# A two-layer graph attention kernel: the filler products of the first stage are left out

## The chip, the cores and the metric

The kernel runs on one core of one Trainium2 chip. The metric is the device time of one execution in microseconds (us). Before the change the median of 3 runs is 1088.02 us (1085.83 to 1091.85).

## The reference

The input is x (2048 nodes x 512 features, f32) and adj, a 2048 x 2048 matrix of zeros and ones. Two residual blocks follow each other:

```
h = max(layernorm(x), 0);  x = x + L0(h, adj)
h = max(layernorm(x), 0);  x = x + L1(h, adj)

L0: seq = h @ W_seq, 16 heads of 32
    scores[i,j] = leaky_relu(seq_i . a1 + seq_j . a2, 0.2), masked by adj, softmax over j
    elu((attn @ seq) @ W_out + b_out)
L1: the same attention with 8 heads of 64, elu, then an MLP 512 -> 256 -> 128 -> 256 -> 512
```

## The kernel before

The program is five stages, one after the other: `first_transform` (line 693), `attention` for layer 0, `middle` (line 1054), `attention` for layer 1 and `mlp`. Each stage is a `nc.Block()` with one instruction stream per engine, written out by hand and tied together by semaphores. All engines meet at the end of a stage.

The first stage handles 16 tiles of 128 nodes. For each tile t: SyncE loads x (`load_x`) and a megabyte of the adjacency matrix (`load_adj`); VectorE takes the layer norm statistics (`stats_of`), GpSimd the inverse root, VectorE normalises (`normal`); TensorE transposes the tile by four transposes through the identity matrix (`turn`, line 977, its instructions at L982); ScalarE takes the high part of the transposed tile out of PSUM (`high`, L809) and VectorE the low part (`low`, L888); then TensorE multiplies by the weights (`product`, line 985). A product is 24 matmuls of 272 columns in `split_scored` (L686, L687, L689): high by high, high by low and low by high, over four slices of 128 features and two halves of the columns. In between ScalarE and VectorE turn the adjacency numbers into a byte mask (`to_mask`, L823 and L896).

The weights need work before the first product. TensorE multiplies the transposed W_seq by the attention vectors, 16 f32 matmuls that are 32 columns wide with a full 128x128 stationary operand each (L1026, each recorded as two instructions). ScalarE copies the sum as its high part (`wa_high`, L851), then takes `high(1)`, then the last two of the four weight slices (`w_part`, L842). VectorE forms the low parts behind it (L940, `low(1)`, `w_rest`, L929). `product(0)` waits for `wa_low`, for all four `w_low` and for `low_ready`.

Filler products are f32 matmuls of the identity matrix by itself, written into a PSUM bank that nobody reads (`keep_warm`, line 656, its matmuls at L660; each is recorded as two instructions, with a weight load each). The first stage has 26 of them: 10 at its head, as soon as the identity matrix is made, 4 behind `turn(0)`, and 12 behind `turn(1)`, ahead of `product(0)`. They stand in TensorE's one stream, so what follows them in the code is issued after them. The next stage begins with 20 fillers of its own (L567), and later stages have some too.

From there on TensorE's stream is `turn(s)`, `product(s - 1)` for s = 2 to 15, with the counting of empty rows and the turning of scores after every fourth product, as the printed code shows.

Of the kernel before, what the change touches and what calls it, by code (L numbers as in the profile page):

```python
# [34 lines left out]
def rows(it, n=P):  # L35

    return slice(it * n, (it + 1) * n) if isinstance(it, int) else bass.ds(it * n, n)
# [618 lines left out]
def keep_warm(nc, to, ident, count):  # L656


    for _ in range(count):
        nc.tensor.matmul(to[:, 0:P], ident[:, :], ident[:, :], start=True, stop=True)  # L660


def turn_scores(nc, to, sc, g, ident):


    per = P // SC
    return nc.tensor.transpose(to[:, rows(g)], sc[:, per * g:per * g + per, :].rearrange("p t c -> p (t c)"), ident[:, :])


def spread_row(nc, to, s_rows, g, ident):  # L670


    for l in range(P // SC):
        last = nc.tensor.matmul(to[:, rows(l)], ident[:, l * SC:l * SC + 1].to_broadcast([P, P]), s_rows[:, rows(g)],
                                start=True, stop=True)
    return last


def split_scored(nc, out, left, w_parts):


    n = len(left)
    for kt in range(n):
        lh, ll = left[kt]
        for q in range(2):
            nc.tensor.matmul(out[:, q, 0:WQ], lh, w_parts[0][:, kt, q, :], start=(kt == 0), stop=False)  # L686
            nc.tensor.matmul(out[:, q, 0:WQ], lh, w_parts[1][:, kt, q, :], start=False, stop=False)  # L687
        for q in range(2):
            last = nc.tensor.matmul(out[:, q, 0:WQ], ll, w_parts[0][:, kt, q, :], start=False, stop=(kt == n - 1))  # L689
    return last  # L690


def first_transform(nc, tag, x_dram, adj_t, w_dram, wt_dram, a_dram, v, mask, e_col, w, wt, a_blk, w_parts, xs, adj, acc, e_row,
# [59 lines left out]
    def out_banks(b):  # L753

        return ps[:, 2 + 2 * b:4 + 2 * b, :]

    with nc.Block() as block:

        @block.sync
        def _(sp):  # L760
            def load_x(t):
                if t >= 4:
                    sp.wait_ge(xn_ready, t - 3)
                sp.dma_start(xs[:, t % 4, :], x_dram[rows(t), :]).then_inc(x_loaded[t % 4], 16)

            def load_adj(u):
                if u >= 4:
                    wait_masked(sp, u - 4)
                sp.dma_start(adj[:, u % 4, :, :].rearrange("p a i -> p (a i)"), adj_t[u]).then_inc(adj_loaded[u % 4], 16)

            load_x(0)
            load_x(1)
            for k in range(2):
                sp.dma_start(w[:, 2 * k:2 * k + 2, :], w_dram[2 * P * k:2 * P * (k + 1), :].rearrange("(a p) f -> p a f", p=P)
                             ).then_inc(w_loaded[k], 16)
            load_x(2)
            load_adj(0)
            load_x(3)
            for u in range(1, NT):
                load_adj(u)  # L780
                if u + 3 < NT:
                    load_x(u + 3)
# [192 lines left out]
        @block.tensor  # L975
        def _(pe):
            def turn(t):
                pe.wait_ge(xn_ready, t + 1)
                if t >= 2:
                    pe.wait_ge(low_ready, t - 1)  # L980
                for kt in range(KT):
                    last = nc.tensor.transpose(ps[:, t % 2, rows(kt)], xn[:, t % 2, rows(kt)], ident[:, :])  # L982
                last.then_inc(turned, 1)

            def product(t):
                if t == 0:
                    pe.wait_ge(wa_low, 1)
                    pe.wait_ge(w_low, KT)
                pe.wait_ge(low_ready, t + 1)
                if t >= 2:  # L990
                    pe.wait_ge(v_out, t - 1)
                    pe.wait_ge(s_out, t - 1)
                split_scored(nc, out_banks(t % 2), [(h_parts[0][:, t % 2, kt, :], h_parts[1][:, t % 2, kt, :])
                                                    for kt in range(KT)], w_parts).then_inc(summed, 1)

            def count(b):
                pe.wait_ge(joined, 2 * b + 2)
                if b:
                    pe.wait_ge(row_out, b)
                for a in range(4):  # L1000
                    last = nc.tensor.matmul(ps[:, 6, :], ones8[:, :].bitcast(fp8), acc[:, 8 + a, :].bitcast(fp8),
                                            start=(a == 0), stop=(a == 3))
                last.then_inc(counted, 1)

            def turn_rows(n):
                pe.wait_ge(parted, 2 * n + 2)
                if n:
                    pe.wait_ge(rows_out, n)
                turn_scores(nc, ps[:, 7, :], sc, n, ident).then_inc(rows_turned, 1)

            def spread(n):
                pe.wait_ge(rows_out, n + 1)
                pe.wait_ge(e_ready, n + 1)
                if n:
                    pe.wait_ge(row_out, n)
                spread_row(nc, ps[:, 6, :], s_rows, n, ident).then_inc(row_spread, 1)

            pe.wait_ge(const, 3)
            keep_warm(nc, ps[:, 6, :], ident, 10)
            pe.wait_ge(const, 6)  # L1020
            turn(0)
            keep_warm(nc, ps[:, 6, :], ident, 4)
            pe.wait_ge(wa_loaded, 32)
            for k in range(KT):
                for f in range(KT):
                    last = nc.tensor.matmul(ps[:, 7, SC * f:SC * f + SC], wt[:, k, rows(f)], a_blk[:, k, :],  # L1026
                                            start=(k == 0 and f == 0), stop=(k == KT - 1 and f == KT - 1))
            last.then_inc(wa_summed, 1)
            turn(1)
            keep_warm(nc, ps[:, 6, :], ident, 12)  # L1030
            for s in range(1, NT + 1):
                if 2 <= s < NT:
                    turn(s)
                if s == NT:
                    count(3)
                product(s - 1)
                if s >= 5 and s % 4 == 1:
                    turn_rows(s // 4 - 1)
                    count(s // 4 - 1)
                if s >= 6 and s % 4 == 2:  # L1040
                    spread(s // 4 - 1)
            turn_rows(3)
            pe.wait_ge(e_ready, 4)
            for t in range(NT):
                last = nc.tensor.matmul(ps[:, 0, t:t + 1], e_row[:, rows(t)].bitcast(fp8), one_hot[:, :],
                                        start=(t == 0), stop=(t == NT - 1))
            last.then_inc(e_turned, 1)
            pe.wait_ge(top_ready, 1)
            nc.tensor.matmul(ps[:, 1, 0:P], top[:, 0:1].to_broadcast([P, P]), ident[:, :], start=True,
                             stop=True).then_inc(top_spread, 1)  # L1050
            spread(3)
# [676 lines left out]
```

## Time and profile before

| | |
|---|---|
| median of 3 runs | 1088.02 us (1085.83 to 1091.85) |
| the profiled execution, its own time | 1084.15 us |
| its span, first to last instruction | 1082.0 us |
| mean granted TensorE clock | 0.994 |
| TensorE busy | 1047.3 us (97%) |
| VectorE busy | 937.7 us (87%) |
| ScalarE busy | 803.1 us (74%) |
| first product starts at | 17.63 us |
| next stage's first instruction on TensorE at | 90.11 us |

A busy engine is one that has an instruction in flight; the records of consecutive matmuls overlap, so the pace of a group is read from its first start to the next group's start and not from the duration of one. The granted clock is the share of 2.4 GHz: 1.00 is 2.4 GHz, 0.50 is 1.2 GHz.

### The profile page before, as it was taken

What the parts mean: (1) busy time and instruction counts of PE and PEld (TensorE: products, weight loads), DVE (VectorE), ACT (ScalarE), POOL (GpSimd) and SP (SyncE); (2) the same over time, 40 slices, a digit from 0 to 9 for tenths busy, and PEclk for the clock granted to TensorE, in tenths of its full rate; (3) what the DMA queues carried; (4) which work ended last, traced back from release to release, by engine and by line L of the source; (5) the groups of instructions that cost most, each with busy time, mean ns of one, the idle gap of its engine ahead of it and who ended that gap; (6) DMA issues with size and microseconds to landing.
All of it is one profiled execution on the core that took longest, in us unless ns stands there. A gap on an engine that the chain in (4) does not pass through costs nothing. (4 is left out here: it accounts for less than half of the span.)

```text
span 1082.0 us, 32103 instructions
## 1 busy us (share of the span) xinstructions
PE 1047.3 (97%) x14146; PEld 1017.8 (94%) x14146; DVE 937.7 (87%) x1115; ACT 803.1 (74%) x735; POOL 85.9 (8%) x108
## 2 busy tenths in 40 slices
PE   8998999999999999999899989999999999999797
PEld 8888999999999999999799889999999999999685
DVE  4878999999999999997977669889898898986666
ACT  4667999999999999993333379596696966962553
POOL 1110011111111111100022310000000000000000
PEclk9998999999999999999999999999999999999999
DMA  9844111111111111101222111010100001000412
GB/s 364 320 174 164 41 41 42 42 41 41 42 58 63 42 41 41 41 3 32 88 88 71 48 43 40 2 40 2 41 33 9 40 1 41 26 16 21 156 59 98
DMA packets 20799, 70.19 MB, mean 65 GB/s; under 512 B 1856, under 2 KB 2496, under 8 KB 15680
## 3 DMA queue, kind: packets, MB, share of 16 engines
q1 hardware_dynamic: 20000, 67.12, 17.0%
q8 instruction: 112, 1.84, 0.7%
q10 hardware_dynamic: 672, 1.11, 0.3%
q14 instruction: 15, 0.12, 0.0%
HBM read 59.64 MB, written 8.59 MB: 63 GB/s over the span
## 5 line engine op out<-in xcount | busy, mean ns | idle before, releaser
L627 PE MATMUL ps<-a0parts,a0t_buf 128*128 128x99 bf16 (+1 forms) x4096 | 402.0, 213 | 2.6 <-DVE sums L418 0.9
L269 ACT ACTIVATE a0t_buf<-s,a0shift 128x2048 int8<-128x2048 f32 x207 | 393.7, 1989 | 2.7 <-ACT a0shift L252 2.5
L627 PEld LDWEIGHTS ps<-a0parts,a0t_buf 128*128 128x128 fp8e4 x4096 | 379.1, 96 | 4.5 <-issue 4.5
L627 PE MATMUL ps<-a1parts,a1t_buf 128*128 128x195 bf16 x2048 | 361.9, 250 | 0.3 <-issue 0.3
L628 PE MATMUL ps<-a1parts,a1u_buf 128*128 128x195 bf16 x2048 | 361.9, 249 | 0.0
L628 PE MATMUL ps<-a0parts,a0u_buf 128*128 128x99 bf16 x3584 | 332.2, 207 | 0.0
L628 PEld LDWEIGHTS ps<-a0parts,a0u_buf 128*128 128x128 fp8e4 x3584 | 329.9, 96 | 0.0
L269 ACT ACTIVATE a1t_buf<-s,a1shift 128x1024 int8<-128x1024 f32 x253 | 264.7, 1135 | 1.3 <-ACT a1shift L255 1.2
L627 PEld LDWEIGHTS ps<-a1parts,a1t_buf 128*128 128x128 fp8e4 x2048 | 197.0, 96 | 0.4 <-issue 0.4
L628 PEld LDWEIGHTS ps<-a1parts,a1u_buf 128*128 128x128 fp8e4 x2048 | 196.8, 96 | 0.0
L385 DVE TENSOR_TENSOR a0t_buf<-a0t_buf,mask 128x2048 uint16<-128x2048 uint16 x128 | 155.2, 1213 | 1.0 <-DVEq L342 0.2
L418 DVE TENSOR_REDUCE sums<-ps 128x264 f32<-128x792 f32 (+1 forms) x94 | 113.8, 1249 | 40.8 <-PE ps L628 40.6
L399 DVE TENSOR_TENSOR a1u_buf<-a1t_buf,mask 128x2048 uint16<-128x2048 uint16 x64 | 78.4, 1224 | 1.9
L396 DVE TENSOR_SCALAR a0u_buf<-a0t_buf 128x2048 uint16<-128x2048 uint16 x112 | 77.4, 691 | 2.2
L385 DVE TENSOR_TENSOR a1t_buf<-a1t_buf,mask 128x2048 uint16<-128x2048 uint16 x64 | 78.0, 1220 | 0.8 <-ACT a1t_buf L269 0.2
L628 PE MATMUL ps<-a0parts,mask 128*128 128x99 bf16 x512 | 70.9, 207 | 0.0
L243 ACT ACTIVATE sums<-sums 128x1024 f32<-128x1024 f32 (+1 forms) x8 | 8.1, 1007 | 81.1 <-DVE sums L464 81.1
L362 DVE TENSOR_SCALAR a0t_buf<-s,a0shift 128x2048 uint8<-128x2048 f32 x49 | 62.7, 1280 | 0.0
L628 PEld LDWEIGHTS ps<-a0parts,mask 128*128 128x128 fp8e4 x512 | 48.9, 95 | 0.0
L1474 ACT ACTIVATE p_o<-ps,s 128x512 f32<-128x512 f32 (+1 forms) x40 | 24.9, 687 | 24.7 <-PE ps L48 24.7
L298 DVE TENSOR_TENSOR a0parts<-a0parts 128x1056 f32<-128x1056 f32 (+3 forms) x36 | 40.7, 1131 | 0.2
L660 PE MATMUL ps<-ident 128*128 128x128 f32 x214 | 33.8, 326 | 6.5 <-PEq L171 2.4
(191 smaller groups left out, 1327.2 us busy)
## 6 DMA issues: line engine op xcount, KB each, us to landing
s<-s_rows SPq DMA_DIRECT2D x22, 1024.0 KB, 4.7
t_adj<-in_adj_t SPq DMA_DIRECT2D x16, 1024.0 KB, 6.7
t_xs<-in_x SPq DMA_DIRECT2D x16, 256.0 KB, 4.5
m_xs<-in_x SPq DMA_DIRECT2D x16, 256.0 KB, 2.8
x<-m_xs SPq DMA_DIRECT2D x16, 256.0 KB, 2.0
mask<-x SPq DMA_DIRECT2D x4, 1024.0 KB, 9.4
out<-mask SPq DMA_DIRECT2D x8, 512.0 KB, 2.8
t_wt<-in_wt_seq ACTq DMA_DIRECT2D x1, 1024.0 KB, 8.1
```

What stands on the lines that cost most here:

```text
L243: act.activation(sums[:, its, D1 + 1:2 * D1], sums[:, its, 0:D], ACT.Exp).then_inc(exp_ready, 1)
L269: act.activation(t_buf[:, half, jt, :].bitcast(i8), s1[:, b, half * QN:(half + 1) * QN], ACT.Sign if mean is not None else ACT.Identity, b ...
L298: return nc.vector.tensor_tensor(w[:, :, :, c, :], w[:, :, :, c - 1, :], w.bitcast(bf16)[:, :, :, c - 1, 1::2], ALU.subtract)
L362: nc.vector.tensor_scalar(t_buf[:, half, jt, :], s1[:, b, half * QN:(half + 1) * QN], shift[:, 1, b, jt:jt + 1], *how).then_inc(done, 1)
L385: nc.vector.tensor_tensor(t, t, mk, ALU.bitwise_and).then_inc(t_ready, 1)
L396: nc.vector.tensor_scalar(words(u_buf[:, half, at:at + CH, :]), words(t_buf[:, half, jts, :]), 1, 0x4040, ALU.logical_shift_right, ALU.bit ...
L399: nc.vector.tensor_tensor(words(u_buf[:, half, at:at + CH, :]), words(t_buf[:, half, jts, :]), words(mask[:, jts, half * QN:(half + 1) * QN]),
L418: nc.vector.tensor_reduce(sums_of(b)[:, it:it + 4, :].rearrange("p k (m d) -> p k m d", m=2), psum[:, 4 * g * TW:4 * (g + 1) * TW].rearran ...
L627: nc.tensor.matmul(out_t, t_tile, t_values, start=(jt == 0 and first_in_bank), stop=False)
L628: last = nc.tensor.matmul(psum[:, it * TW + W3:it * TW + 2 * W3], others, moving(b, slice(other_values, other_values + 1)), start=False, s ...
L660: nc.tensor.matmul(to[:, 0:P], ident[:, :], ident[:, :], start=True, stop=True)
L1474: act.activation(to[:, h, :], ps[:, BANK[n][h], :], ACT.Relu, bias=bias).then_inc(high[n], 1)
```

## The change

The three calls of `keep_warm` in the first stage's TensorE stream go. The wait for the identity matrix (`const`, 3) stays, and nothing else is moved, added or renumbered.

```
             pe.wait_ge(const, 3)
-            keep_warm(nc, ps[:, 6, :], ident, 10)
             pe.wait_ge(const, 6)
             turn(0)
-            keep_warm(nc, ps[:, 6, :], ident, 4)
             pe.wait_ge(wa_loaded, 32)
             for k in range(KT):
                 for f in range(KT):
                     last = nc.tensor.matmul(ps[:, 7, SC * f:SC * f + SC], wt[:, k, rows(f)], a_blk[:, k, :],
                                             start=(k == 0 and f == 0), stop=(k == KT - 1 and f == KT - 1))
             last.then_inc(wa_summed, 1)
             turn(1)
-            keep_warm(nc, ps[:, 6, :], ident, 12)
             for s in range(1, NT + 1):
                 if 2 <= s < NT:
                     turn(s)
```

## Rows read from the trace of the kernel before

**Rows 1.** The page, part 1: busy us (share of the span) and instructions.
```profile
PE 1047.3 (97%) x14146; PEld 1017.8 (94%) x14146; DVE 937.7 (87%) x1115; ACT 803.1 (74%) x735; POOL 85.9 (8%) x108
```

**Rows 2.** Timeline of the matmuls, 0 to 32 us: start us, us, what.
```profile
1.55 4.64 PE L660 MATMUL ps<-ident 128*128 128x128 f32 x20 [1.55 <-POOL ident L789]
6.32 0.67 PE L982 MATMUL ps<-ident,t_xn 128*128 128x128 f32 x4
6.83 1.06 PE L660 MATMUL ps<-ident 128*128 128x128 f32 x8
9.34 3.76 PE L1026 MATMUL ps<-t_a_blk,t_wt 128*128 128x32 f32 x32 [1.46 <-DMA t_wt<-in_wt_seq]
12.94 0.83 PE L982 MATMUL ps<-ident,t_xn 128*128 128x128 f32 x4
13.55 4.33 PE L660 MATMUL ps<-ident 128*128 128x128 f32 x24
17.63 0.37 PE L686 MATMUL ps<-t_w,t_h 128*128 128x272 f32 x1
...
20.73 0.60 PE L982 MATMUL ps<-ident,t_xn 128*128 128x128 f32 x4
21.09 0.37 PE L686 MATMUL ps<-t_w,t_h 128*128 128x272 f32 x1
...
24.17 0.60 PE L982 MATMUL ps<-ident,t_xn 128*128 128x128 f32 x4
```

**Rows 3.** Timeline of the weight loads in the same stretch.
```profile
1.55 4.34 PEld L660 LDWEIGHTS ps<-ident 128*128 128x128 f32 x20 [1.55 <-POOL ident L789]
...
6.72 0.97 PEld L660 LDWEIGHTS ps<-ident 128*128 128x128 f32 x8
9.34 3.65 PEld L1026 LDWEIGHTS ps<-t_a_blk,t_wt 128*128 128x128 f32 x32 [1.65 <-DMA t_wt<-in_wt_seq]
```

**Rows 4.** Line 1026: count, ns min/median/max, first and last start us.
```profile
L1026 PEld LDWEIGHTS ps<-t_a_blk,t_wt x32: 186/192/192, 9.3 to 12.8; 128*128 128x128 f32 x32
```

**Rows 5.** Line 660 in 1.5:5.5, 6.7:8 and 13.9:16.2 us, same columns.
```profile
L660 PEld LDWEIGHTS ps<-ident x19: 288/333/338, 1.5 to 5.3; 128*128 128x128 f32 x19
...
L660 PEld LDWEIGHTS ps<-ident x8: 190/192/192, 6.7 to 7.5; 128*128 128x128 f32 x8
...
L660 PEld LDWEIGHTS ps<-ident x12: 333/333/333, 13.8 to 16.1; 128*128 128x128 f32 x12
```

**Rows 6.** Windows, TensorE: stretch, length, busy (count), granted clock, DMA share, GB/s.
```profile
1.50:2.50 1.00, 0.95 (x4) 1.00 0.72 126
...
13.00:13.25 0.25, 0.25 (x4) 0.98 1.00 393
13.25:14.00 0.75, 0.75 (x6) 0.50 1.14 448
...
16.60:17.00 0.40, 0.40 (x5) 0.93 1.02 399
```

**Rows 7.** Timeline of ScalarE, the weights' part.
```profile
7.03 0.60 ACT L809 ACTIVATE t_h<-ps 128x512 fp32r<-128x512 f32 x1 [4.07 <-PE ps L982]
9.74 1.15 ACT L842 ACTIVATE t_w<-t_w 128x512 fp32r<-128x512 f32 x2 [2.12 <-DMA t_w<-in_w_seq]
13.14 0.28 ACT L851 ACTIVATE t_w<-ps 128x128 fp32r<-128x128 f32 x1 [2.24 <-PE ps L1026]
13.80 0.60 ACT L809 ACTIVATE t_h<-ps 128x512 fp32r<-128x512 f32 x1 [0.39 <-PE ps L982]
14.29 1.14 ACT L842 ACTIVATE t_w<-t_w 128x512 fp32r<-128x512 f32 x2
```

**Rows 8.** Timeline of VectorE, the weights' last part.
```profile
15.04 1.28 DVE L929 TENSOR_TENSOR t_w<-t_w 128x512 fp32r<-128x512 f32 x2
```

**Rows 9.** Windows over every engine, first stage from its first product on.
```profile
17.63:87.00 69.37, 63.32 (x503) 59.87 (x501) 51.46 (x96) 42.57 (x68) 7.56 (x14) 1.00 0.67 249
```

**Rows 10.** Waits, 0 to 95 us: who waited for whom, total us, times, longest.
```profile
PE ps L667 <- DVE sc L918: 4.5, 4, 1.9
```

**Rows 11.** Waits of the SyncE queue, same stretch.
```profile
SPq L764 <- DVE t_xn L883: 40.9, 12, 9.3
...
SPq L769 <- ACT mask L823: 9.0, 7, 4.5
```

**Rows 12.** Timeline of the matmuls at the next stage's head.
```profile
90.11 7.11 PE L660 MATMUL ps<-ident 128*128 128x128 f32 x40 [1.39 <-PEq L757]
```

**Rows 13.** Windows, TensorE, columns as in rows 6, the same place.
```profile
88.00:89.00 1.00, 0.73 (x6) 0.67 0.00 0
...
91.00:95.00 4.00, 4.00 (x21) 0.50 0.20 37
95.00:95.20 0.20, 0.20 (x3) 0.60 0.00 0
95.20:95.50 0.30, 0.30 (x5) 1.00 1.10 218
```

More of the change, by code:

```diff
@@ L1018, in _ @@
             pe.wait_ge(const, 3)
-            keep_warm(nc, ps[:, 6, :], ident, 10)
             pe.wait_ge(const, 6)
             turn(0)
-            keep_warm(nc, ps[:, 6, :], ident, 4)
             pe.wait_ge(wa_loaded, 32)
@@ L1029, in _ @@
             turn(1)
-            keep_warm(nc, ps[:, 6, :], ident, 12)
             for s in range(1, NT + 1):
```

## The prediction, made before the changed kernel ran

> **What bounds the kernel now.** I read the page's first part first: TensorE has something in flight for 1047 of 1082 us [rows 1], so what delays its stream by one microsecond is likely to delay the end by one. The change touches only the first 18 us, so I then read the timeline of TensorE there [rows 2]. It shows who sets the start of the first product, at 17.63 us: the 24 records of filler end right there, with no idle time between. Behind them nothing else is late: VectorE's last low part of the weights starts at 15.04 and takes 1.28 us, so it ends at 16.32 [rows 8]. The fillers therefore hold the first product by about 1.2 us (a tenth for the semaphore: 16.4 against 17.63).
>
> The chain that leads to 16.32 begins on TensorE. The narrow products of line 1026 start when their DMA lands, at 9.34, and their last record ends at 9.34 + 3.76 = 13.10 [rows 2]. ScalarE starts the copy of their sum at 13.14, waits 0.39 us for the second turn, takes it at 13.80, and copies the last two weight slices from 14.29 to 15.43 [rows 7]; VectorE follows to 16.32 [rows 8]. None of these waits for anything but its predecessor. So there are two clocks to look at: how fast line 1026 runs, and how fast the first product runs.
>
> The third view is the granted clock [rows 6]. It says 1.00 from the start, falls to 0.50 at about 13.25, and is back by about 16.6. The durations contradict its beginning. A weight load of the same filler takes 333 ns (median) from 1.5 to 5.3 us, 192 ns at 6.7, and 333 ns again in the stretch from 13.9 to 16.2, which is granted 0.50 [rows 5]. So the first 20 records ran at the lower level (1.2 GHz) although the column says 1.00, and the higher level (2.4 GHz) came between 5.5 and 6.7 us. What the engine did before it fell at 13.25 also matters: 3.6 us of line 1026, products of only 32 columns. What it did before each rise is the fillers.
>
> The Trainium skill, page "TensorE: Matmul & The Clock Gate", section "What's actually happening", says that the throttled state is the default and activity releases it, which fits the durations and not the column; the same page warns under "Seeing it yourself" that trace events of the clock are unreliable. By this rule the first rival below gets little chance.
>
> **The change part by part.**
>
> Head, 10 fillers (20 records, 1.55 to 6.19) [rows 2]. They lie beside the load of x and its layer norm; the first turn starts at 6.32 when the normalised tile is there. Removing them saves nothing by itself. It takes the cover of the clock: the first turn and line 1026 then run at the lower level. The turn (0.67 us) gets perhaps 0.3 us longer; ScalarE takes it at 7.03 for 0.60 us and is then idle until the weights land at 9.74 [rows 7], so that costs nothing.
>
> Behind the first turn, 4 fillers (8 records, 6.83 to 7.89) [rows 2]. Nothing waits for them either: line 1026 starts at its DMA, 1.46 us after they end. Without both groups line 1026 is preceded only by four transposes.
>
> Line 1026 at the lower level. No row shows it there. Its pace is that of its weight loads: 32 in 3.65 us, 0.114 us each, where the fillers' 8 take 0.97, 0.121 each [rows 3], and both records have the same 192 ns [rows 4, 5]. At the lower level 20 filler loads take 4.34 us, 0.217 each [rows 3]. So 32 x 0.217 = 6.9 us in place of 3.65: +3.3. Bounds: nothing, if the first rival holds; +3.65 for a plain doubling; from the records' ratio, 333/192 = 1.73, +2.7. I take 3.3, the pace of the nearest row. I don't expect that the clock rises within it: at the higher level the same 3.6 us of narrow products stood in front of a fall [rows 2, 6].
>
> The Trainium skill, same page, section "Step-by-step: what each phase is for", says a weight load's time goes with the number of columns of the stationary operand, and here that is 128 whether the product is 32 or 128 wide. This is what makes a narrow product worth as much cold time as a filler. By a rule of streamed columns alone line 1026 would be a quarter of the filler's time, which rows 3 contradict.
>
> The second turn. It took 0.83 us at 12.94, half of it already at the lower level, against 0.60 us at 20.73 [rows 2]. Fully there I add 0.1 us.
>
> So the chain on ScalarE and VectorE shifts by 3.4 us as a whole, and the first product may start at 16.4 + 3.4 = 19.8 us. Before, it started at 17.63. The 12 fillers (24 records, 13.55 to 17.63) thus give back 1.2, and the start is late by 3.4 - 1.2 = +2.2 us.
>
> The first products at the lower level. In front of them nothing raises the clock any more. Three stretches show how long its work ran at the lower level before the clock rose: from 1.55 to somewhere between 5.5 and 6.7 (about 4.5 us), from 12.94 or 13.55 to about 16.6 (3.1 to 3.7 us) and from 90.11 to about 95.1 (5.0 us) [rows 2, 5, 6, 12, 13]. I take 4.3 us. At the higher level a product takes 24.17 - 21.09 = 3.08 us, 0.128 each [rows 2]. No row shows one of 272 columns at the lower level; bounds are nothing and a doubling; the fillers' pace ratio is 0.217/0.121 = 1.8, and I take that. Of 4.3 us at the lower level 1 - 1/1.8 = 44% is lost: +1.9 us. Low end 3.1 x 0.44 = 1.4; high end the whole stretch at 0.50 in rows 13, from about 88.3 to 95.1, at a doubling: 6.8 x 0.5 = 3.4.
>
> What carries it to the end. From the first product on TensorE is busy for 63.3 of 69.4 us [rows 9]; its gaps are waits for things made from its own products, such as the 4.5 us for the scores [rows 10], so they shift along. The loads are not ahead of or behind a fixed clock: SyncE waits for buffers that the same loop frees [rows 11]. So nothing absorbs the delay, and nothing makes it larger.
>
> The sum: +3.3 + 0.1 - 1.2 + 1.9 = +4.1 us. With the ends: 2.7 + 0.1 - 1.2 + 1.4 = +3.0 and 3.65 + 0.1 - 1.2 + 3.4 = +6.0. The profiled execution took 1084.15 us (span 1082.0 and 2.2 around it), so it would take 1088.2; the median of the runs shown is 3.9 us above it, 1088.0, and with the change 1092.1.
>
> **The rivals.**
>
> First, on the other side: the clock column is right and TensorE has the higher level from the start, so the fillers bought nothing and only stand in the way of the first product. Line 1026 then keeps its 3.65 us, the product starts at 16.4 instead of 17.63, and the time is 1.2 us less, 1086.8. For it: the 1.00 from 1.5 us on [rows 6]. Against it: 333 against 192 ns for the same load at the same granted 1.00 [rows 5]. It decides wherever line 1026 keeps its pace. Even then the products may be slow for a while, since a fall at 13.25 came with full cover: then -1.2 + 1.9 = +0.7, 1088.7.
>
> Second: the delay is made but swallowed on the way, because DMA or the mask work paced the stage. Then 0 to +1, about 1088.5. For it: 6 us of TensorE's idle time in the stage [rows 9]. Against it: those gaps hang on its own products [rows 10], and the SyncE queue waits for buffers and not the engines for loads [rows 11].
>
> Third: the clock stays low for longer than any stretch shows, as transposes, evictions and products alternate without a dense block in front. With 10 us at the lower level the loss is 10 x 0.44 = 4.4 in place of 1.9: +6.6, 1094.6. For it: in rows 2, 5 and 12 every rise came during fillers, and none is shown during products. Against it: 24 matmuls of 272 columns follow without a gap [rows 2].
>
> **How the numbers follow.** A measurement of this kernel can tell about 0.5%, 5.4 us. Chances: forecast 0.66, first rival 0.10 (its two forms together), second 0.11, third 0.13. Forecast 1092.1 with its own range 1089.5 to 1095. The range reaches down to the second rival's lower part and up to the third: 1087.6 to 1096.2, with a run's own spread of a few us [1085.83 to 1091.85] in it. Slower by over 5.4 us: the third rival and a fifth of the forecast, 0.27. Faster by over 5.4 us: no mechanism, only spread, 0.03. The rest, 0.70, is within.
>
> **What would show it.** In the timeline: the first turn still at 6.3; line 1026 still starting at 9.34 and taking near 7 us; its weight loads near 333 ns; the first product at 19.8; its 24 matmuls over 5 us rather than 3.1; the pace of 3.44 us per tile (20.73 to 24.17) from the third tile on; the next stage's first filler near 94.2 instead of 90.11. If line 1026 takes 3.7 us, the first rival holds. If the next stage begins under 91.5 although the first product was late, the second does. If the third and fourth product still run over 4 us, the third does. The forecast is also wrong if the later stages differ by more than a microsecond or two, for which I see no reason.

## The result and the profile after

The changed kernel takes 1090.4 us in the median of 20 runs (1088.18 to 1092.44); the kernel before, measured beside it 20 times, takes 1086.03 us (1083.98 to 1091.85). The ratio is 1.0032, with a 95% interval of 1.0020 to 1.0044: slower by 2.2 to 4.8 us, about 3.5. The difference of the two medians, 4.4 us, lies within that. The forecast was +4.1 us, to 1092.1. The profiled execution of the changed kernel took 1091.55 us, with a span of 1089.4.

The first view is the timeline of TensorE's matmuls in the changed kernel, columns as in [rows 2]. Line numbers below the first edit are one lower for each removed line: L1024 is the L1026 of before.

```profile
6.38 1.08 PE L982 MATMUL ps<-ident,t_xn 128*128 128x128 f32 x4 [6.38 <-DVE t_xn L883]
9.36 7.03 PE L1024 MATMUL ps<-t_a_blk,t_wt 128*128 128x32 f32 x32 [1.89 <-DMA t_wt<-in_wt_seq]
16.20 1.09 PE L982 MATMUL ps<-ident,t_xn 128*128 128x128 f32 x4
19.95 0.57 PE L686 MATMUL ps<-t_w,t_h 128*128 128x272 f32 x1 [2.66 <-issue]
...
20.55 0.43 PE L686 MATMUL ps<-t_w,t_h 128*128 128x272 f32 x1
...
21.91 0.43 PE L686 MATMUL ps<-t_w,t_h 128*128 128x272 f32 x1
...
23.75 0.29 PE L686 MATMUL ps<-t_w,t_h 128*128 128x272 f32 x1
...
24.50 0.60 PE L982 MATMUL ps<-ident,t_xn 128*128 128x128 f32 x4
...
27.95 0.60 PE L982 MATMUL ps<-ident,t_xn 128*128 128x128 f32 x4
```

Read it from the top. The first turn stands where it stood. The narrow products start at 9.36, when their DMA lands, but take 7.03 us, not 3.76 [rows 2]. The second turn follows at 16.20. TensorE is then idle for 2.66 us. The profile names no releaser for this wait (`issue`), but the timelines of ScalarE and VectorE show the weights' chain ending just before it ends:

```profile
17.83 1.14 ACT L842 ACTIVATE t_w<-t_w 128x512 fp32r<-128x512 f32 x2
18.57 1.28 DVE L929 TENSOR_TENSOR t_w<-t_w 128x512 fp32r<-128x512 f32 x2
```

The last low part of the weights ends at 18.57 + 1.28 = 19.85 us. The first product starts at 19.95 and needs 4.55 us up to the third turn, where it needed 3.10 [rows 2]. From there the pace is the old one: 27.95 - 24.50 = 3.45 us per tile.

The weight loads of line 1024, and the matmuls of line 686 from 19.9 to 23.1 us and from 23.3 to 28 (count, ns min/median/max, first and last start):

```profile
L1024 PEld LDWEIGHTS ps<-t_a_blk,t_wt x32: 286/333/333, 9.4 to 15.9; 128*128 128x128 f32 x32
...
L686 PE MATMUL ps<-t_w,t_h x5: 428/428/567, 20.0 to 22.8; 128*128 128x272 f32 x5
...
L686 PE MATMUL ps<-t_w,t_h x11: 287/288/372, 23.2 to 27.4; 128*128 128x272 f32 x11
```

A weight load of line 1024 takes 333 ns where it took 192 [rows 4], exactly the two values that the fillers showed [rows 5]. The products change from 428 to 288 ns at about 23.2 us. Their pace at the lower level is read from the starts of L686, six matmuls apart: 20.55 to 21.91 is 1.36 us, 0.227 each. At the higher level six take 0.75 us (23.75 to 24.50), 0.125 each. The ratio is 1.36/0.75 = 1.8.

And the granted clock over the same stretches (columns as in [rows 6]):

```profile
12.00:14.00 2.00, 2.00 (x11) 1.00 1.03 412
20.00:22.00 2.00, 2.00 (x9) 1.00 1.01 417
```

The column says 1.00 through all of it, while the durations say 1.2 GHz. It showed the same 1.00 over the first fillers of the kernel before [rows 6]. In every profile of this case the column starts at 1.00 and can be relied on only from its first recorded fall on.

The stage ends late by the same amount. This is the last turning of the scores; in the kernel before it started at 85.80.

```profile
89.58 0.33 PE L667 MATMUL ps<-ident,sc 128*128 128x128 f32 x1 [0.63 <-DVE sc L918]
```

The third turn was late by 24.50 - 20.73 = 3.77 us, this one by 3.78. The spans differ by more, 1089.4 - 1082.0 = 7.4 us; the experiments show where that came from.

### The profile page after: what moved, and what is told of

Same layout as the page of the kernel before. It is cut to its first block and busy times, and to the rows that moved or that the text cites. A ratio compares the mean times of both kernels' runs of the same rounds, so it can differ in the third digit from the quotient of the medians.

```text
span 1089.4 us, 31999 instructions
## 1 busy us (share of the span) xinstructions
PE 1046.4 (96%) x14094; PEld 1015.9 (93%) x14094; DVE 938.0 (86%) x1115; ACT 803.2 (74%) x735; POOL 86.0 (8%) x108
## 5 line engine op out<-in xcount | busy, mean ns | idle before, releaser
L146 POOL TENSOR_TENSOR v<-sums 128x512 f32<-128x512 f32 x14 | 14.9, 1065 | 311.3 <-DVE a0u_buf L396 311.3
```

## Experiments

Each kernel below was timed in 12 runs against 23 to 35 of the kernel before, but for the third profiles of the two kernels, which are one execution each. Each has one profile. "Third turn" is the start of `turn(2)` in the profile, the mark behind the first product.

### Each group of fillers alone

The first kernel leaves out the 10 fillers at the head:

```
             pe.wait_ge(const, 3)
-            keep_warm(nc, ps[:, 6, :], ident, 10)
```

> Only the 10 fillers at the head are gone; the 4 behind the first turn and the 12 behind the second stay. My theory (the head's fillers are what lifts the clock for line 1026's narrow products): the first turn and the 4 fillers run at the lower level, from 6.4 to about 9 us, and that is too little to raise it; line 1026's weight loads are near 333 ns and it takes about 7 us, so the second turn comes at 16.2. Then 24 filler records hold the first product until about 20.5 to 22, and it runs at the higher level. Third turn (turn(2), 20.73 us in the kernel before, 24.50 in the changed one) at 24 to 25; total +3.5 to +4.5 us over the kernel before. Rival (the 4 fillers alone lift it): line 1026 takes under 5 us, third turn at 21 to 22, total within 1.5 us of before.

Measured: ratio 1.0012 (0.9995 to 1.0030), line 1026 at 7.04 us, first product at 21.61, third turn at 24.72.

```profile
6.29 1.09 PE L982 MATMUL ps<-ident,t_xn 128*128 128x128 f32 x4 [6.29 <-DVE t_xn L883]
7.17 1.92 PE L660 MATMUL ps<-ident 128*128 128x128 f32 x8
9.92 7.04 PE L1025 MATMUL ps<-t_a_blk,t_wt 128*128 128x32 f32 x32 [0.83 <-DMA t_wt<-in_wt_seq]
16.77 1.09 PE L982 MATMUL ps<-ident,t_xn 128*128 128x128 f32 x4
17.66 4.20 PE L660 MATMUL ps<-ident 128*128 128x128 f32 x24
21.61 0.37 PE L686 MATMUL ps<-t_w,t_h 128*128 128x272 f32 x1
```

In this profile the 4 fillers alone did not lift the clock: line 1025 took what it takes with none. The 12 fillers did, since the first matmul of the product has the short duration, 0.37 us. So far the stage went as the theory had it. The total did not: +1.3 us, between -0.5 and +3.3, where +3.5 to +4.5 was expected.

The second leaves out the 4 fillers behind the first turn:

```
             turn(0)
-            keep_warm(nc, ps[:, 6, :], ident, 4)
```

> Only the 4 fillers behind the first turn are gone; the 10 at the head and the 12 stay. Theory: the clock is up by 6.4 us, but TensorE then idles from 7 to 9.3 us, and line 1026 is narrow, so the clock falls inside line 1026 and not behind it: line 1026 takes 5 to 7 us in place of 3.7, third turn at 22 to 24, total +1.5 to +3.5 us. Rival (the gap is too short to lose the clock before line 1026 ends): line 1026 3.7 us, third turn at 20.7, total within 0.5 us of before.

Measured: ratio 1.0007 (0.9992 to 1.0021), +0.8 us with an interval from -0.9 to +2.3, where +1.5 to +3.5 was expected; line 1026 again at 7.04 us, third turn at 23.55. Here the clock had risen, and the column (now right, since it has fallen once) shows where it went:

```profile
6.33 0.63 PE L982 MATMUL ps<-ident,t_xn 128*128 128x128 f32 x4 [0.48 <-DVE t_xn L883]
9.06 7.04 PE L1025 MATMUL ps<-t_a_blk,t_wt 128*128 128x32 f32 x32 [2.10 <-DMA t_wt<-in_wt_seq]
```

The windows of the same kernel, TensorE, columns as in [rows 6]:

```profile
8.00:9.00 1.00, 0.00 (x0) 0.88 1.05 406
9.00:10.00 1.00, 0.94 (x5) 0.50 1.08 416
```

The first turn still ran at the higher level (0.63 us against 1.09 in the run above). Then TensorE was idle from 6.96 to 9.06, and the clock fell within that gap, at about 8.8. The expected 5 to 7 us for the line came out at the slow end. So in these two profiles neither the head's fillers nor those in the gap kept line 1026 at the higher level alone. That they never do is not shown by one profile of each.

The third leaves out the 12 fillers ahead of the first product:

```
             turn(1)
-            keep_warm(nc, ps[:, 6, :], ident, 12)
             for s in range(1, NT + 1):
```

> Only the 12 fillers ahead of the first product are gone. Theory: line 1026 keeps its 3.7 us, the first product starts at 16.4 in place of 17.63, but at the lower level for 3 to 5 us (a loss of 1.4 to 2.2): third turn at 20.9 to 21.7 (before: 20.73), total +0.2 to +1.0 us, not to be told from no change. Rival (the fillers only stand in the way): the first product runs at the higher level, third turn at 19.5, total -1.2 us.

Measured: ratio 1.0003 (0.9986 to 1.0020), which agrees with the theory's total. Its profile does not agree with the reason:

```profile
6.99 1.06 PE L660 MATMUL ps<-ident 128*128 128x128 f32 x8
9.46 6.42 PE L1026 MATMUL ps<-t_a_blk,t_wt 128*128 128x32 f32 x32 [1.42 <-DMA t_wt<-in_wt_seq]
15.70 1.09 PE L982 MATMUL ps<-ident,t_xn 128*128 128x128 f32 x4
19.45 0.57 PE L686 MATMUL ps<-t_w,t_h 128*128 128x272 f32 x1 [2.66 <-issue]
...
24.50 0.60 PE L982 MATMUL ps<-ident,t_xn 128*128 128x128 f32 x4
```

The instructions ahead of line 1026 are those of the kernel before, and yet the line took 6.42 us and not 3.76, and the third turn came at 24.50 and not at the 20.9 to 21.7 expected. This was the surprise of the study: if the first profile of the kernel before was not typical, the largest term of my sum hung on one draw.

The fourth is the changed kernel again:

> The changed kernel once more, for a second profile of it. Theory: the first stage is the same within half a microsecond in every execution (third turn at 24.0 to 25.0, scores' last turn at 89 to 90), and what differs between executions is where the clock falls at the later stage borders: the half-clock stretches of about 524 to 530 and 1008 to 1014 us in its first profile come at other places or lengths here. Rival (the change moved those stretches there itself): the same stretches at the same places, and a profiled time near 1091.5 again.

Measured: ratio 1.0030 (1.0017 to 1.0042), a second measurement of the effect, which agrees with 1.0032. Profiled time 1090.16, line 1024 at 7.04 us, third turn at 25.17 and the scores' last turn at 91.36, where 24.0 to 25.0 and 89 to 90 were expected. The last turn came 1.8 us later than in the first profile, so the first stage is not the same within half a microsecond in every execution. The half-clock stretches of this profile are at about 76, 93 and 526 us; those near 1009 and 1077 of the first profile are missing, and one near 76, inside the stage, is new. With the same kernel they come at different places, so the rival falls for these; the one near 525 came in both.

### Is the first profile of the kernel before typical?

> The kernel before once more, for a second profile. Its first profile had line 1026 at 3.76 us and the third turn at 20.73 us. The run without the 12 fillers had the same instructions ahead of line 1026 and yet took 6.42 us there, with the clock falling at about 10. Theory: where the clock falls around line 1026 differs from execution to execution also in the kernel before, so that this profile may show line 1026 anywhere from 3.7 to 6.5 us and the third turn anywhere from 20.7 to 24; the fillers ahead of it then protect it only in some executions, and the gain of +3.3 in the sum's first term is its high end, not its mean. Rival (the kernel before always has 3.76, and the missing 12 fillers change something ahead of them): line 1026 at 3.7 to 3.9 us and the third turn at 20.7 again.

The same kernel as before, no edit. Ratio to itself 0.9988 (0.9972 to 1.0004): an unchanged kernel can read 1.3 us faster than itself here. Profile:

```profile
7.23 1.06 PE L660 MATMUL ps<-ident 128*128 128x128 f32 x8
9.39 6.01 PE L1026 MATMUL ps<-t_a_blk,t_wt 128*128 128x32 f32 x32 [1.10 <-DMA t_wt<-in_wt_seq]
15.21 1.09 PE L982 MATMUL ps<-ident,t_xn 128*128 128x128 f32 x4
16.09 5.09 PE L660 MATMUL ps<-ident 128*128 128x128 f32 x24
20.94 0.37 PE L686 MATMUL ps<-t_w,t_h 128*128 128x272 f32 x1
...
24.04 0.60 PE L982 MATMUL ps<-ident,t_xn 128*128 128x128 f32 x4
```

```profile
10.00:11.00 1.00, 1.00 (x10) 0.78 1.12 442
11.00:12.00 1.00, 1.00 (x6) 0.50 1.00 418
```

The clock fell at about 10.6 us, inside line 1026, and not behind it at 13.25 [rows 6]. The third turn came at 24.04, within half a microsecond of the changed kernel's 24.50. A third profile fell in between:

> The kernel before, for a third profile. Its first two had line 1026 at 3.76 and 6.01 us and the third turn at 20.73 and 24.04. Theory: again a draw between 3.7 and 6.5, third turn between 20.7 and 24.1, and a fall of the clock somewhere between 10 and 13.3 us. Rival: one of the two profiles was an exception, and this one repeats the other within 0.2 us.

```profile
8.57 4.70 PE L1026 MATMUL ps<-t_a_blk,t_wt 128*128 128x32 f32 x32
...
18.49 0.37 PE L686 MATMUL ps<-t_w,t_h 128*128 128x272 f32 x1
...
21.58 0.60 PE L982 MATMUL ps<-ident,t_xn 128*128 128x128 f32 x4
```

And one more of the changed kernel:

> The changed kernel, for a third profile. Its first two had line 1026 at 7.03 and 7.04 us, and the first product at 4.55 and 5.51 us to the third turn. Theory: line 1026 at 7.0 again, since nothing ahead of it lifts the clock; the first product between 4.3 and 5.6 us, by where the clock rises; third turn at 24.0 to 25.3. Rival (line 1026 draws here too): under 6.5 us.

```profile
8.94 7.04 PE L1024 MATMUL ps<-t_a_blk,t_wt 128*128 128x32 f32 x32 [1.48 <-DMA t_wt<-in_wt_seq]
...
19.54 0.57 PE L686 MATMUL ps<-t_w,t_h 128*128 128x272 f32 x1 [2.66 <-issue]
...
25.09 0.60 PE L982 MATMUL ps<-ident,t_xn 128*128 128x128 f32 x4
```

So the three profiles of each kernel give:

| | before | after |
|---|---|---|
| line 1026, us | 3.76, 6.01, 4.70 | 7.03, 7.04, 7.04 |
| first product starts | 17.63, 20.94, 18.49 (mean 19.02) | 19.95, 19.66, 19.54 (mean 19.72) |
| first product to third turn | 3.10, 3.10, 3.09 | 4.55, 5.51, 5.55 (mean 5.20) |
| third turn | 20.73, 24.04, 21.58 (mean 22.12) | 24.50, 25.17, 25.09 (mean 24.92) |
| scores' last turn | 85.80, 90.24, 87.81 (mean 87.95) | 89.58, 91.36, 91.31 (mean 90.75) |
| from there to the end of the span | 996.2, 996.5, 999.7 | 999.8, 996.6, 996.6 |

The difference of the means at the third turn is 2.8 us: 0.7 from the later start and 2.1 from the slower product. It is still 2.8 at the stage's end. With three profiles of each kernel, and 3.3 us between the earliest and the latest third turn of the kernel before, it is a rough figure. Against the mean of before, 22.12, the third turn was 2.6 us late without the head's fillers, 1.4 without the 4 and 2.4 without the 12, again in one profile each. The rest of the program takes 996.2 to 999.8 us. The two long rests, 999.7 and 999.8, one of each kernel, are those of the only two of these six profiles that have half-clock stretches near 1010 and near 1077 us. The first profile of after drew the long rest, the first of before the shortest first stage, and so their spans stood 7.4 us apart.

### Half of the last group

```
             turn(1)
-            keep_warm(nc, ps[:, 6, :], ident, 12)
+            keep_warm(nc, ps[:, 6, :], ident, 6)
```

> The 12 fillers ahead of the first product are cut to 6; the rest as before. In the changed kernel TensorE idles for 2.66 us between the second turn and the first product, which 12 records at 0.217 us fill. Theory: they end before the weights are there, so they never hold the first product, and it starts 2.7 to 3.6 us after the second turn; what it loses at the lower level is up to 1.5 us. Third turn 0 to 1.2 us earlier than in the kernel before for the same duration of line 1026, total -1.2 to +0.5 us. Rival (12 are needed to have the clock up at the first product): its matmuls run at the lower level for 3 us or more, total +0.5 to +1.5 us.

Measured: ratio 0.9988 (0.9971 to 1.0005), -1.3 us with an interval that includes nothing.

```profile
9.30 5.57 PE L1026 MATMUL ps<-t_a_blk,t_wt 128*128 128x32 f32 x32 [0.87 <-DMA t_wt<-in_wt_seq]
14.69 1.09 PE L982 MATMUL ps<-ident,t_xn 128*128 128x128 f32 x4
15.58 2.55 PE L660 MATMUL ps<-ident 128*128 128x128 f32 x12
18.44 0.36 PE L686 MATMUL ps<-t_w,t_h 128*128 128x272 f32 x1 [0.31 <-issue]
```

The fillers end before the weights are there (0.31 us of idle time left), the product starts 3.75 us after the second turn, as with none, and its first matmul has the short duration, 0.36 us. In this execution 6 did what 12 do, without the wait: in the three profiles of before the product started 4.69, 5.73 and 5.41 us after the second turn. The time does not settle it: the kernel before, unchanged, measured beside it, gave the same ratio to itself, 0.9988.

### Taking the weights' chain off the path

If the chain behind line 1026 holds the first product, moving the two weight slices ahead of it must bring the product forward. On ScalarE, and in the same way on VectorE (`w_rest(2)` and `w_rest(3)` ahead of `wa_low` and `low(1)`):

```
+            for k in range(2, KT):
+                w_part(k)
             act.wait_ge(wa_summed, 1)
             act.activation(w_parts[0][:, :, :, QF:WQ], ps[:, 7, 0:KT * SC].rearrange("p (k q c) -> p k q c", q=2, c=S2),
                            ACT.Copy).then_inc(wa_high, 1)
             high(1)
-            for k in range(2, KT):
-                w_part(k)
```

With the 10 and the 4 fillers, without the 12:

> The last two weight slices (high parts on ScalarE, low parts on VectorE) are taken ahead of the wait for line 1026's sum, and the 12 fillers are gone; the 10 and the 4 stay. If the chain line 1026, wa_high, high(1), two slices, two low parts is what sets the first product, it now ends 2.5 to 2.8 us sooner: the first product starts 1.3 to 1.6 us after the second turn's start in place of 3.75, and runs partly at the lower level. Theory: total -1.5 to -3.0 us against the kernel before. Rival (something else is late there, the second weight DMA or the mask work of ScalarE): the first product starts no sooner than 3 us after the second turn, total within 0.7 us of before.

```profile
8.86 3.76 PE L1026 MATMUL ps<-t_a_blk,t_wt 128*128 128x32 f32 x32 [0.72 <-DMA t_wt<-in_wt_seq]
12.46 0.64 PE L982 MATMUL ps<-ident,t_xn 128*128 128x128 f32 x4
13.31 0.39 PE L686 MATMUL ps<-t_w,t_h 128*128 128x272 f32 x1 [0.22 <-DVE t_w L942]
...
17.95 0.60 PE L982 MATMUL ps<-ident,t_xn 128*128 128x128 f32 x4
```

Measured: ratio 0.9976 (0.9960 to 0.9992), 2.6 us faster than the kernel before. The product starts 0.85 us after the second turn in place of 3.75 (1.3 to 1.6 was expected), so the chain was the bound. The kernel with the same fillers and the old order had 1.0003, so the gain is that of the order, as far as the intervals tell. A second measurement:

> The kernel with early weight slices and without the 12 fillers once more, beside the one above on the same chip and for a second profile. Theory: the first time its ratio was 0.9976; again 0.996 to 0.999, so that it stands ahead of both kernels. In its profile line 1026 anywhere from 3.7 to 6.5 us, with the third turn at 17.9 us for 3.76 and up to 21 for 6.4. Rival (the first result was a favourable draw of executions): ratio 0.999 to 1.001.

Ratio 0.9970 (0.9953 to 0.9987), median 1083.68 us; line 1026 at 5.01 us and the third turn at 19.36 in this profile. The result holds: this version beats both kernels.

Without any filler:

> The same order of the weights' work, and all 26 fillers gone. Theory: line 1026 at the lower level, 7.0 us, second turn at 16.0 to 16.3, first product at 17.2 to 17.7 in place of 19.95 of the changed kernel, at the lower level for 3 to 5 us; third turn at 21.7 to 22.9; total -2.5 against the changed kernel, so +0.5 to +1.5 us against the kernel before. Rival (the chain is not what holds the product): total near +3.4 us as the changed kernel.

Measured: ratio 1.0010 (0.9994 to 1.0026), +1.1 us against the kernel before where the changed kernel has +3.3 to +3.5. Line 1024 took 7.04 us, the product started at 16.47 and the third turn came at 20.58, both sooner than expected (17.2 to 17.7 and 21.7 to 22.9). Against the kernel with fillers (1083.44 median beside it, 1087.21 here) the 14 fillers at head and gap are worth 3.8 us (the two intervals leave some 2.5 us on either side), in an order where nothing gives their time back. The profiles show less: third turns at 17.95 and 19.36 with the 14 fillers, 20.58 without, 1.9 us for the means, which that margin holds too.

With 10 fillers behind the first turn in place of 4:

> As the kernel with the early weight slices and without the 12 fillers, but with 10 fillers behind the first turn in place of 4 (20 records in place of 8, so TensorE works until 9.1 to 9.3 us and not only until 7.9 to 8.3). In five profiles with 10 and 4 fillers ahead of it line 1026 took 3.76, 6.01, 6.42, 5.57 and 3.76 us, 5.1 in the mean; without them 7.04. Theory: the idle gap ahead of line 1026 is what lets the clock fall early in it; with the gap filled line 1026 takes 3.7 to 5 us, and it starts no later than 9.6. Total -0.5 to -1.5 us against the same kernel with 4. Rival (line 1026's narrow products alone bring the fall): 3.7 to 6.4 us as before, or the fillers hold it up by a few tenths; total within 0.3 us of the kernel with 4.

```profile
7.07 2.40 PE L660 MATMUL ps<-ident 128*128 128x128 f32 x20
9.30 3.66 PE L1026 MATMUL ps<-t_a_blk,t_wt 128*128 128x32 f32 x32
```

Measured: ratio 0.9971 (0.9952 to 0.9989), median 1083.45 us against 1083.68 of the kernel with 4. Line 1026 had 3.66 us in the one profile, but that is within what 4 fillers give at times, and the expected 0.5 to 1.5 us did not come. The clock fell here too, although TensorE had no idle time ahead of line 1026: the granted clock is 1.00 up to 13 us, 0.82 from 13 to 14 and 0.50 from 14 to 15. An idle gap in front of the line is therefore not needed for the fall. Whether the longer cover does anything for the time stays open.

## Why the prediction was right

**The place and the sign.** Every step could be found where it was named. The first turn at 6.3 and line 1026 at its DMA's landing did not move. The line ran at the pace forecast from the fillers' weight loads: 6.9 us forecast, 7.03 measured. The first product was forecast at 19.8 and started at 19.95. The ratio of the two levels for a product was put at 1.8 and is 1.36/0.75 = 1.8. The loss in it was put at 1.9 us and is 1.45, 2.41 and 2.45 in three profiles. The third turn was late by 3.8 against the profile on which the sum rests, with 4.1 forecast. Nothing absorbed it on the way: 3.77 became 3.78 at the stage's end. The next stage's first filler came at 94.48 (94.2 forecast). Two of the listed signs did not come in the first profile. The first product took 4.55 us and not over 5, as it did in the other two. And the rest of the program differed by 3.6 us between the two first profiles, where more than one or two was named as a sign against the forecast. The other profiles show that either kernel has such rests (996.2 to 996.6, and 999.7 and 999.8), so it does not count against the mechanism.

**The term that was mis-sized.** "So 32 x 0.217 = 6.9 us in place of 3.65: +3.3" is right for what the changed kernel does and wrong for what the kernel before does. 3.65 is the best case. With the 10 and the 4 fillers ahead of it line 1026 took 3.76, 6.01, 4.70, 6.42, 5.57, 3.76 and 5.01 us in seven profiles, 5.0 in the mean; with one of the two groups or both missing it took 7.03 or 7.04 each time. The fillers there save 2.0 us in the mean and not 3.3. For the same reason "+1.2 given back" by the 12 fillers is low: a product can start 3.75 us after the second turn, and in the second and third profile of before it started 5.73 and 5.41 after, a hold of 2.0 and 1.7. By the means the first product starts 0.7 us late and not 2.2. They give 2.8 us in all where I had 4.1. The measured interval, 2.2 to 4.8 us, holds both, so that the total came out near 4.1 does not confirm this term. The profile that I was given showed the cover at its best, with the fall of the clock behind line 1026 [rows 6]; I read one execution's moment of the fall as a property of the kernel. That the fall stood right behind a stretch of narrow products should have raised the question whether it can also come inside it.

The time itself, 1092.1 forecast and 1090.4 measured, was off mostly by its base: the three runs that I had gave 1088.02 for the kernel before, the 20 runs 1086.03.

**The rivals.** The first, that the column is right and the clock is up from the start, is refuted: the line's weight loads take 333 ns under a column of 1.00. Its weaker form named something true, since the fall comes even with full cover. The second, that the delay is swallowed, is refuted by 3.77 and 3.78. The third, a clock that stays low for 10 us, did not come: it was back about 3.3 us after the product's start in the first profile and about 5.3 us after it in the other two, and in all three the second product ran at full pace.

**Who is responsible for what.** Leaving out one group at a time gives 1.0012, 1.0007 and 1.0003, none of them to be told from no change, and leaving out all gives 1.0030 and 1.0032. The three add to +0.0022, and their intervals are too wide to say whether the parts make the whole. The profiles give a reason why they need not: without either of the first two groups line 1026 took its full 7.04 us, and the 12 fillers run to their end whatever the clock is, so they give part of it away.

## What to carry to other kernels

Fillers at the head of a kernel are worth having only if what stands behind them is on the path, and here only if the clock stays up until it begins: with a gap of 2.1 us it did not, in one profile, with gaps of up to 1.5 us it did, in seven. A group that the next work must wait for should be no longer than the idle time it fills; the profile with 6 in place of 12 speaks for that, its time does not settle it. Before pricing cover from one profile, look at where the clock fell, and ask whether it could as well have fallen a few microseconds sooner: a second profile answers that. Here the larger gain lay in the order of the work: 2.6 to 3.3 us against the kernel before, for moving two slices ahead of a wait on which they never depended, with the 12 fillers left out as well. Without any filler the same move is worth about 2.3 us (1.0010 against 1.0030 to 1.0032).

## What the runs showed of the hardware

The granted-clock column is 1.00 at the start of every profile, although matmuls and weight loads there have the durations of 1.2 GHz (333 ns for a weight load, 428 for a product of 272 columns); in the changed kernel it was still wrong at 22 us. Durations are the safer reading.

In all eight profiles in which the clock was up when the products of 32 columns (line 1026) began, it fell during them or within 1.3 us behind their end, at about 13.25, 10.6 and 11.2 us in the three of the kernel before. In the six in which it was down when they began, it stayed down through all of their 7.04 us. That their width is the reason is not shown, since no run has wider products in their place.

The clock can also fall inside the stage. TensorE is idle for 1.88 us ahead of a turning of the scores, and in the second profile of the kernel before, shown here, it fell within a microsecond of the turning's start. In the first it did not, with the same 1.88 us of idle time ahead of the turning at 71.39:

```profile
74.72 0.33 PE L667 MATMUL ps<-ident,sc 128*128 128x128 f32 x1 [1.88 <-DVE sc L918]
```

The windows there, in the same second profile, columns as in [rows 6]:

```profile
75.00:76.00 1.00, 1.00 (x5) 0.70 0.00 0
76.00:77.00 1.00, 1.00 (x6) 0.50 0.00 0
```

The first profile of either kernel has no such fall. The other two of each have one, and there the way from the third turn to the scores' last turn is 66.2 us long in place of 65.1.
